# Loops written out, next batch's layer norm in the last group, last sums and output of a batch among the gate and up matmuls

## What was changed

The loops over the batches and over the three `plan_body` passes become Python loops, so their instructions are written out, and `Counts` gives constants and not registers. The loops over the middle feed-forward groups stay hardware loops. The statistics, scaling, transposes and high and low parts of the next batch's first group move into the last feed-forward group of the batch before (the first batch still makes its own). In `plan_last` the sums and the output of the last tile leave the step order: TensorE transposes the feed-forward's tokens without them, and issues the sums after the first gate and up pair and the output after the third, into banks 4 and 5, which the down products use later. The third part of that group's layer norm stands two `ST` steps earlier.

```diff
 class Counts:
 
-    def __init__(self, engine, per_pass):
-        self.engine = engine
+    def __init__(self, per_pass):
         self.per_pass = per_pass
-        self.before = {k: engine.alloc_register(f"before_{k}") for k in per_pass}
-        self.scaled = engine.alloc_register("scaled")
-        self.value = [engine.alloc_register(f"count_{i}") for i in range(4)]
-        self.n = 0
+        self.before = {}
 
     def start(self, passes, counted=None):
 
-        for k, n in self.per_pass.items():
-            self.engine.reg_mul(self.scaled, passes, n)
-            self.engine.reg_add(self.before[k], self.scaled, LEAD + (counted[k] if counted else 0))
+        self.before = {k: passes * n + LEAD + (counted[k] if counted else 0) for k, n in self.per_pass.items()}
 
     def __call__(self, kind, offset):
-        if offset == 0:
-            return self.before[kind]
-        self.n += 1
-        register = self.value[self.n % len(self.value)]
-        self.engine.reg_add(register, self.before[kind], offset)
-        return register
+        return self.before[kind] + offset
 
...
-                at = self.steps.index(("ST", end - 1))
+                at = self.steps.index(("ST", end - 3))
                 self.steps[at:at] = [("LN", 2)]
 
+        self.late = {("SUM", tiles - 1): 4, ("Y", tiles - 1): 5} if which == "last" else {}
...
+    def chosen(self, kinds=None, early=None, late=None):
+
+        if late is not None:
+            return [late]
+        return [s for s in self.steps if (kinds is None or s[0] in kinds) and s not in self.late
                 and (early is None or early == (s[0] == "PROJ" and s[1] < EARLY))]
 
...
-        return self.place[s] % RING
+        return self.late.get(s, self.place[s] % RING)
...
-            with pool.Fori(0, B) as b:
+            for b in range(B):
                 ln, f = b * LN_PER_BATCH, b * 2 * GROUPS
-                rsqrt(ln)
+                if b == 0:
+                    rsqrt(ln)
                 ffn(f, None, ln + 1)
                 with pool.Fori(1, GROUPS - 1) as g:
                     ffn(f + g, ln + g * 2, ln + g * 2 + 1)
                 ffn(f + GROUPS - 1, ln + 2 * GROUPS - 2, None)
                 attention(plan_first, b, 0)
-                with pool.Fori(0, KV - 1) as kv:
+                for kv in range(KV - 1):
                     attention(plan_body, b, kv)
                 attention(plan_last, b, KV - 1)
                 with pool.Fori(0, GROUPS - 1) as g:
                     ffn(f + GROUPS + g, None, ln + 2 * GROUPS + 1 + g)
-                ffn(f + 2 * GROUPS - 1)
+                ffn(f + 2 * GROUPS - 1, None, ln + LN_PER_BATCH if b < B - 1 else None)
 
 
...
                             act.wait_ge(ring_ready, count("ring", plan.ready_no["SUM", 0]))
                         nc.scalar.activation(probsT[:, i % P_SLOTS, :], ring_bank[plan.bank(s)][:, :], ACT.Exp).then_inc(exp_done, 1)
 
-            with act.Fori(0, B) as b:
+            for b in range(B):
                 ln, f = b * LN_PER_BATCH, b * 2 * GROUPS
-                keep_hi(ln)
+                if b == 0:
+                    keep_hi(ln)
                 ffn(f)
                 keep_hi(ln + 1)
...
                 ffn(f + 2 * GROUPS - 1)
+                if b < B - 1:
+                    keep_hi(ln + LN_PER_BATCH)
 
 
         @block.vector
...
-            def ffn(f, g, this=None, following=None, loaded=None, meanwhile=None):
+            def ffn(f, g, this=None, following=None, loaded=None, meanwhile=None, then=None, between={}):
...
                             ln_apply(this, g - 1, xn_attn, this - 1)
+                    if m in between:
+                        between[m]()
                     if following is not None:
                         step = m - (3 if this is not None else 0)
                         if step == 0:
                             if loaded is not None:
                                 dve.wait_ge(x_loaded, loaded)
-                            ln_stats(following, g + 1)
+                            ln_stats(following, g + 1 if then is None else then)
                         elif step == 1:
                             ln_var(following)
                         elif step == 2:
-                            ln_apply(following, g + 1, xn_first, following - 1 if this is not None else following)
+                            ln_apply(following, g + 1 if then is None else then, xn_first, following - 1 if this is not None else following)
                 if following is not None:
                     keep_lo(f + 1)
...
                                                 ALU.add).then_inc(ring_emptied["dve"], 1)
 
-            with dve.Fori(0, B) as b:
+            for b in range(B):
                 ln, f, loads = b * LN_PER_BATCH, b * 2 * GROUPS, b * GROUPS * 16
-                dve.wait_ge(x_loaded, loads + 16)
-                ln_stats(ln, 0)
-                ln_var(ln)
-                ln_apply(ln, 0, xn_first, ln)
-                keep_lo(f)
+                if b == 0:
+                    dve.wait_ge(x_loaded, 16)
+                    ln_stats(ln, 0)
+                    ln_var(ln)
+                    ln_apply(ln, 0, xn_first, ln)
+                    keep_lo(f)
                 ffn(f, 0, None, ln + 1, loads + 32)
                 with dve.Fori(1, GROUPS - 1) as g:
                     ffn(f + g, g, ln + g * 2, ln + g * 2 + 1, (b * GROUPS + g) * 16 + 32)
                 ffn(f + GROUPS - 1, GROUPS - 1, ln + 2 * GROUPS - 2, meanwhile=lambda: attention(plan_first, b, 0, early=True))
                 attention(plan_first, b, 0, early=False)
 
-                with dve.Fori(0, KV - 1) as kv:
+                for kv in range(KV - 1):
                     attention(plan_body, b, kv)
                 attention(plan_last, b, KV - 1)
+                dve.wait_ge(ring_emptied["dve"], (b + 1) * KV * per_pass["dve"] - len(plan_last.late) + LEAD)
+                dve.sem_inc(ln_step)
                 keep_lo(f + GROUPS)
-                dve.wait_ge(ring_emptied["dve"], (b + 1) * KV * per_pass["dve"] + LEAD)
-                dve.sem_inc(ln_step)
-                with dve.Fori(0, GROUPS - 1) as g:
+
+                def last_sums():
+                    attention(plan_last, b, KV - 1, late=("SUM", TILES - 1))
+
+                def last_output():
+                    attention(plan_last, b, KV - 1, late=("Y", TILES - 1))
+                    dve.wait_ge(ring_emptied["dve"], (b + 1) * KV * per_pass["dve"] + LEAD)
+                    dve.sem_inc(ln_step)
+
+                ffn(f + GROUPS, 0, None, ln + 2 * GROUPS + 1, between={0: last_sums, 2: last_output})
+                with dve.Fori(1, GROUPS - 1) as g:
                     ffn(f + GROUPS + g, g, None, ln + 2 * GROUPS + 1 + g)
-                ffn(f + 2 * GROUPS - 1, GROUPS - 1)
+                if b < B - 1:
+                    ffn(f + 2 * GROUPS - 1, GROUPS - 1, None, ln + LN_PER_BATCH, loads + GROUPS * 16 + 16, then=0)
+                else:
+                    ffn(f + 2 * GROUPS - 1, GROUPS - 1)
 
 
         @block.tensor
...
-            def ffn(f, this=None, following=None, kept=None, meanwhile=None):
+            def ffn(f, this=None, following=None, kept=None, meanwhile=None, between={}):
...
+                        between[m]()
                 if this is not None:
                     turn_xn(this, xn_attn)
                 elif following is not None:
...
-                for s in plan.chosen(early=early):
+                    return ring_bank[plan.bank(s)]
+
+                for s in plan.chosen(early=early, late=late):
                     if s[0] == "PROJ":
 
...
 
-            with pe.Fori(0, B) as b:
+            for b in range(B):
                 ln, f = b * LN_PER_BATCH, b * 2 * GROUPS
-                turn_xn(ln, xn_first)
+                if b == 0:
+                    turn_xn(ln, xn_first)
                 ffn(f, None, ln + 1)
                 with pe.Fori(1, GROUPS - 1) as g:
                     ffn(f + g, ln + g * 2, ln + g * 2 + 1, b * GROUPS + g)
                 attention(plan_first, b, 0, early=False)
                 pe.wait_ge(lnT_kept, (b + 1) * GROUPS * DC + LEAD)
                 pe.sem_inc(pe_step)
-                with pe.Fori(0, KV - 1) as kv:
+                for kv in range(KV - 1):
                     attention(plan_body, b, kv)
                 attention(plan_last, b, KV - 1)
+                pe.wait_ge(attn_raw_ready, (b + 1) * KV * per_pass["unit"] + LEAD)
+                turn_xn(ln + 2 * GROUPS, xn_first)
                 for engine in ("act", "dve", "exp"):
-                    pe.wait_ge(ring_emptied[engine], (b + 1) * KV * per_pass[engine] + LEAD)
-                pe.wait_ge(attn_ready, (b + 1) * KV * per_pass["unit"] + LEAD)
-                turn_xn(ln + 2 * GROUPS, xn_first)
-                with pe.Fori(0, GROUPS - 1) as g:
```

(43 more changed lines are left out.)

## The program it belongs to

```python
def ffn(x):                       # weights are int32, times 1/127
    h = silu(x @ wg.T) * (x @ wu.T)          # 256 -> 768
    return h @ wd.T                          # 768 -> 256
def attn(x):                      # 16 heads of 64, 4 key/value heads, causal, rope
    q, k, v = rope(x @ Wq), rope(x @ Wk), x @ Wv
    return softmax(q @ k.T / 8 + causal) @ v @ Wo
x = x + 0.5 * ffn(ln(x))
x = x + attn(ln(x))
x = x + 0.5 * ffn(ln(x))
```

## The kernel as it stood

| | before |
|---|---|
| time, median of 3 (lowest to highest) | 2471.02 us (2470.78 to 2471.19) |
| profiled execution: time, span | 2469.24 us, 2467.2 us |
| mean granted TensorE clock | 0.981 |
| TensorE matmuls busy | 2351.6 us (95%) |
| GpSimd, VectorE, ScalarE busy | 1707.7, 1468.1, 1050.6 us |
| chain that ended last | PE 79%, issue 12%, POOL 6%, DVE 2% |
| instruction queues | 2.06 MB and 1.38 MB |

### One profiled run, no edit

The page is one execution under the profiler, slowest core; times in us unless marked ns, Lnnn a source line. Parts: engine busy times, 40 slices in busy tenths (PEclk is TensorE's granted clock), DMA queues, the critical chain, the costliest instruction groups (busy, mean ns, idle before and its releaser), DMA issues.

```text
span 2467.2 us, 50252 instructions
## 1 busy us (share of the span) xinstructions
PE 2351.6 (95%) x12988; PEld 1689.9 (68%) x13092; DVE 1468.1 (60%) x3418; ACT 1050.6 (43%) x2131; POOL 1707.7 (69%) x1619
## 2 busy tenths in 40 slices
PE   7899999999999999998988999999999999999988
PEld 6667666776677667766866676667766776677667
DVE  5676556665576557654565765476656665576544
ACT  4344444444444444443434444434443444444434
POOL 5456985788568877686435578956985788668854
PEclk9989999999999999999999999999999999999999
DMA  4000000000000000000100000000000000000001
GB/s 133 0 1 1 1 1 3 1 1 2 2 1 2 1 1 2 1 1 1 52 19 1 1 1 1 1 3 1 1 1 2 2 1 1 2 1 1 1 1 34
DMA packets 11670, 17.86 MB, mean 7 GB/s; under 512 B 496, under 2 KB 10224, under 8 KB 11376
## 3 DMA queue, kind: packets, MB, share of 16 engines
q1 hardware_dynamic: 8448, 8.39, 1.1%
q0 software_dynamic: 1088, 3.67, 0.6%
q10 hardware_dynamic: 1840, 2.36, 0.3%
HBM read 10.22 MB, written 4.19 MB: 6 GB/s over the span
## 4 chain that ended last, share of the span: by engine, by line
PE 79%; issue 12%; POOL 6%; DVE 2%; POOLq 0%; DVEq 0%; ACT 0%; ACTq 0%
PE bank L1010 20%; PE bank L1025 20%; PE bank L1008 11%; PE bank L998 11%; PE bank L973 6%; PE bank L1045 4%; POOL split L500 4%; PE bank L984 3%; PE bank L1037 2%; PE bank L911 0%; PE bank L929 0%; POOL rstd L494 0%; DVE bank L804 0%; POOL rotated L519 0%; POOL stage L526 0%
## 5 line engine op out<-in xcount | busy, mean ns | idle before, releaser
L543 POOL TENSOR_TENSOR work<-work 128x512 f32<-128x512 f32 x960 | 1272.6, 1327 | 390.7 <-PE bank L1037 337.9
L657 ACT ACTIVATE work<-bank 128x512 f32<-128x512 f32 x1088 | 646.1, 599 | 655.3 <-PE bank L1010 384.2
L1010 PE MATMUL bank<-split 128*128 128x512 f32 x2176 | 681.7, 394 | 0.0
L801 DVE TENSOR_REDUCE chunk_max<-bank 128x1 f32<-128x512 f32 (+1 forms) x768 | 474.6, 641 | 255.5 <-PE bank L998 253.4
L1025 PE MATMUL bank<-work,values 128*64 128x256 f32 x4352 | 529.7, 385 | 2.9 <-issue 2.6
L1008 PE MATMUL bank<-diag,ones_r 128*128 128x512 f32 x1088 | 478.1, 439 | 23.5 <-issue 13.7
L1010 PEld LDWEIGHTS bank<-split 128*128 128x128 f32 x2176 | 410.9, 189 | 80.7
L1025 PEld LDWEIGHTS bank<-work,values 128*64 128x64 f32 x4352 | 287.7, 136 | 204.1 <-issue 57.5
L998 PE MATMUL bank<-split 128*128 128x512 f32 (+2 forms) x1280 | 423.3, 400 | 3.5 <-DVE chunk_max L804 3.5
L804 DVE CUSTOM_DVE_ANT_0 bank<-bank,causal 128x384 f32<-128x384 f32 (+3 forms) x512 | 284.6, 563 | 136.4 <-PE bank L998 131.8
L998 PEld LDWEIGHTS bank<-split 128*128 128x128 f32 x1280 | 237.6, 191 | 78.9 <-issue 31.8
(11 more groups left out here) (77 smaller groups left out, 2147.0 us busy)
## 6 DMA issues: line engine op xcount, KB each, us to landing
res<-in_L_attn_hidden_states SPq DMA_DIRECT2D x8, 512.0 KB, 3.6
out<-res SPq DMA_DIRECT2D x8, 512.0 KB, 2.9
wqkv<-in_L_attn_Wq POOLq DMA_DIRECT2D x2, 512.0 KB, 8.8
wout<-in_L_attn_Wo POOLq DMA_DIRECT2D x4, 256.0 KB, 11.1
work<-in_L_ffn_w_gate ACTq DMA_DIRECT2D x1, 768.0 KB, 5.0
work<-in_L_ffn_w_up ACTq DMA_DIRECT2D x1, 768.0 KB, 8.0
work<-in_L_ffn_w_down ACTq DMA_DIRECT2D x1, 768.0 KB, 12.0
cos_t<-rope_cos POOLq DMA_DIRECT2D x1, 512.0 KB, 13.9
```

The source lines that it names most:

```text
L543: nc.gpsimd.tensor_tensor(row_acc[:, u % 2, :], probsT[:, i % P_SLOTS, :], other, ALU.add).then_inc(added, 1)
L657: nc.scalar.activation(probsT[:, i % P_SLOTS, :], ring_bank[plan.bank(s)][:, :], ACT.Exp).then_inc(exp_done, 1)
L801: nc.vector.tensor_reduce(cell, src, AX_X, ALU.max).then_inc(ring_emptied["dve"], 1)
L1010: last = nc.tensor.matmul(sb_, keys[:, part, j * P:(j + 1) * P], queries[:, :, u * P:(u + 1) * P], start=False, stop=(part == 1 and j < u))
```

## Forecast, written ahead of the run

The prediction took TensorE to bound the kernel and summed 23 (jumps) + 17 (handover) + 10.5 (batch boundary) + 9 (registers) to about 60 us saved, giving 2411 us, between 2394 and 2434.

## On the chip

The kernel now needs 2.3% less time.

| | before | after |
|---|---|---|
| time, median (lowest to highest) | 2470.9 us (2469.47 to 2471.67), 6 runs | 2414.63 us (2413.72 to 2416.14), 6 runs |
| ratio, 95% interval | | 0.9773 (0.9761 to 0.9786) |
| profiled span | 2467.2 us | 2414.3 us |
| granted clock, mean | 0.981 | 0.991 |
| instruction records | 50252 | 38730 |

A forecast was written before the change was run, and what follows sets the result against it.

The forecast's parts named there:

- TensorE bounds the kernel: Whole kernel: TensorE's matmuls busy 95% of the span; gain only where it stands idle or runs at the lower clock.
- Each of four jumps: Pass loop's jumps back, two batches: 3.4 us wait on issue plus 2.5 us lower clock each, 23 us saved.
- The stop is the jump: Pass loop's end: TensorE's four waits on issue, 13.7 us in all, were put down to the jumps back.
- The other engines' jumps: Pass loop on VectorE, ScalarE and GpSimd: given no term; only TensorE's waits and lower clock were charged.
- Register arithmetic: Hidden behind matmuls in steady stretches; 1.5 us at each of four pass entries without a jump, plus 3 us scattered.
- Handover: Attention to feed-forward, twice: of 15.0 us, 4.8 us work and a 1.6 us wait stay; 8.6 us saved each, 17 us.
- Batch boundary: Between the batches, once: of 15.1 us, 3.2 us work and 1.3 us VectorE hold-up stay; 10.5 us saved.
- The strongest way to the other side: Whole kernel: fetching the written-out stream stalls TensorE at many places, costing more than the 60 us; 2480 us, slower 0.04.

## Looking back

### Why the prediction was right, and which of its terms were not

The forecast was 2411 us, 60 us faster than 2471 us. The time is 2414.63 us, 56.3 us faster (ratio 0.9773, 0.9761 to 0.9786). The main cause is that hardware loops over attention passes stopped the engines at each jump back: with that loop (and the counts in registers that it needs) put back into the changed kernel it took 2439.22 us, 24.6 us more. Placing the last sums and output among the gate and up matmuls brings 14.6 us (2429.27 us without it), and the next batch's layer norm inside the last group 10.1 us (2424.73 us without it). These three are 49.3 of the 56.3 us; of the rest the traces show 4.5 us in the last passes and 2.2 us at the batch boundary.

- *TensorE bounds the kernel, and only idle or half-clock time can be gained.* Right. TensorE's busy time fell by 23 us only (2351.6 to 2328.3 us), at an unchanged 12,988 matmuls, and the granted clock rose from 0.981 to 0.991.

- *Each of four jumps costs 3.4 us of waiting and 2.5 us of lower clock, 23 us in all.* Right in both parts. Between the last projection of one pass and that of the next there were 258.96, 259.10, 259.09 and 259.54 us and are 253.16, 253.20, 253.44 and 253.15 us: 23.7 us. Of the first 5.8 us, 3.25 us was the wait on issue; the rest is matmuls at the lower of the clock's two levels (1.2 GHz instead of 2.4), which was granted behind the idle stretch: a pair of score matmuls took 1.05 us there and 0.63 us elsewhere. So a stop cost nearly twice its length here, through TensorE's clock.

- *The stop is the jump and not the register arithmetic around it.* This was assumed, and the runs bear it out from two sides. The changed kernel with every count back in registers, 11,000 more instructions, took 2415.8 us, not told apart from 2414.63. In the kernel before, with its registers and loops kept and only a prefetch hint put on the jump back, the wait at the jump fell from 3.25 to 0.40 us, and one of 3.31 us appeared where the loop ends. The page "Runtime: NRT & Kernel Launch" of the Trainium skill, section "Instruction fetch mechanics", states that fetching runs ahead only in sequence, and that a taken branch out of the window forces a fetch before execution goes on. This case's traces agree: 3.25 us at the jump, 0.14 us where the loop ended without one.

- *The other engines' jumps do not count.* The prediction charged TensorE's wait alone, which gave the right sum because all engines were written out. With TensorE alone written out the gain was 15.2 us and not 24: VectorE then stood idle for 3.46 us at its own jump, and TensorE waited 0.70 us for a bank behind it.

- *Register arithmetic: 1.5 us at each of four entries into a pass, and 3 us scattered, 9 us.* Mis-sized, the weakest term. With registers back in the changed kernel the time rose by 1.2 us, within the noise. The entries into the first body pass gained nothing (224.4 us from the first output projection to the pass's last, before and after). The last passes did gain 2.4 and 2.1 us, mostly not through registers, which cost 0.5 and 0.7 us there when put back. A good third is one VectorE multiplication that took 1.26 us before, in both batches, and takes 0.43 us after, so that a score matmul no longer waits 0.85 us:

```profile
1086.77 1.26 DVE L832 TENSOR_TENSOR attnT<-attn_raw,recipT 128x256 f32<-128x256 f32 x1 [0.56 <-PE bank L984]
```

```profile
1075.12 0.43 DVE L830 TENSOR_TENSOR attnT<-attn_raw,recipT 128x256 f32<-128x256 f32 x1
```

The traces show what lengthened it: GpSimd. In the kernel before, one of GpSimd's additions had begun 0.31 us ahead of the multiplication, which ended 0.28 us behind the end of that addition; after, the next addition begins 0.26 us behind the start of the multiplication. With registers put back it begins 0.03 us behind, and the multiplication is as short. Why the two engines stand differently to each other, and what the rest of the 2.4 us is, stays open.

- *Handover: 8.6 us each, 17 us.* The mechanism was right and the size a little high: 7.3 and 7.0 us in the traces, 14.6 us by the times when undone. The step that failed is what VectorE would do: the sum had TensorE's work and one wait of 1.6 us for the high and low parts (it was 1.61). But the last sums' chain, the next layer norm and the products of gate and up now share VectorE in that group, and TensorE's wait for it ahead of the sixth up product rose from 0.42 to 1.60 us (0.73 us with the sums and the output put back ahead of the group).

- *Batch boundary: 10.5 us.* It was 12.1 us, 1.6 us more. Of the 15.1 us between the last down product and full speed in the next batch the sum left 3.2 us of work and 1.3 us in which VectorE holds TensorE up; together they came to 3.2 us and not 4.5 (15.1 us less the 11.9 us gained up to that point). The hold-up is most of what was mis-sized: ahead of the sixth up product of the last group it was 0.40 us. And the 7.95 us wait that the sum took for the layer norm was not the layer norm alone: VectorE had stopped 1.93 us on issue ahead of the statistics. With the layer norm back in its place and the batches written out, TensorE's wait for it was 5.82 us. So about 2 us of this term belong to the batch loop.

- *The strongest way to the other side, that the written-out stream starves TensorE.* It did not happen: TensorE's longest wait on issue after is 1.6 us, at transposes where it waited 1.3 to 1.6 us for another engine before, and instruction transfers fell from 2.06 and 1.38 MB to 1.69 and 0.70 MB. That is 68 bytes for each instruction record before and 62 after, so the loop had not spared transfers: each pass was fetched anew before as well. And constants need fewer instructions than registers (38730 records after, 49828 with registers put back).

That the total came out so close is in part luck: the terms that were too high (handover 2.7 us, registers 4.5 us even with the last passes counted to them) and too low (boundary 1.6 us, jumps 0.7 us) partly offset each other, and 1.7 us were lost elsewhere. Against the spans (52.9 us) the sum of 60 us is some 7 us too high, against the measured times (56.3 us) under 4 us.

### What to carry to other kernels

A wait on "issue" that occurs once for each pass of a long loop body is the jump's: count its length and, on TensorE, some three quarters as much again for the lower clock behind it, and check each engine that runs the same loop, since writing out TensorE alone gave 15 of 24 us. Short loop bodies did not pay this: the feed-forward groups, still a hardware loop, follow each other in 19.58 us across a jump and 19.59 us across the loop's exit in the kernel before. They have some 220 TensorE records, an attention pass 3487. A prefetch hint on the branch gained about 5 us at each jump here and lost nearly 6 us at each exit: with two jumps for one exit it kept 8 of 24 us. Work that waits for a tail on other engines can be placed behind independent matmuls, but its VectorE steps then have to be added to that group's VectorE load.

### What the runs showed of the hardware that was not expected

- With a prefetch hint on the jump back, the stop moved to the loop's exit: 3.31 us there, where the same exit without the hint took 0.14 us. In all an exit with the hint cost 5.6 and 6.0 us, about what a jump cost without it (5.7 to 6.4 us).
- VectorE stops about as long as TensorE at a jump: 3.46 us idle, the last 3.0 us of it with its input there.
- 11,000 more register instructions, all for the counts of attention, cost 1.2 us of 2415 us, within the noise.
- VectorE's multiplication of two SBUF tiles (128x256) took 0.42 to 0.43 us in all 474 cases of the eight traces in which no GpSimd operation on two tensors was running as it began. All 234 that took over 0.6 us began while one was running, and each ended 0.28 to 0.29 us behind the end of that one.
